# A scan kernel with experts: one softmax for two chunks, and two experts' up projections in nine of twelve rounds

### What does this kernel compute?

```python
def _combine(left, right, W):
    q = left.reshape(B, T, LANES, hd)            # LANES = 4, hd = 64
    k = right.reshape(B, T, LANES, hd)
    v = ((left + right) @ W).reshape(B, T, LANES, hd)
    scores = jnp.einsum('btld,btmd->btlm', q, k) * hd ** (-0.5)
    att = jax.nn.softmax(scores, axis=-1)
    z = jnp.einsum('btlm,btmd->btld', att, v)
    z = _rms_norm(z) / denom                     # denom = 1, 2, 3, 4 by lane
    return left + z.reshape(B, T, C)

def _pscan2(x, W, identity):                     # 12 steps, d = 1, 2, ... 2048
    while d < T:
        shifted = jnp.concatenate([ident, x[:, :-d]], axis=1)
        x = _combine(shifted, x, W)
        d *= 2

q = _pscan2(x @ W_up.T, U @ Vt, identity)        # U, Vt from svd(W_scan_raw)
Y = q * (x @ W_v.T) @ W_proj.T
# experts: 2 shared, 16 routed (top 4 by softmax), E_DIM = 128
shared = einsum('tse,she->th', gelu(up_s), shared_down)
routed = einsum('tre,rhe->th', gelu(up_r) * gate[:, :, None], routed_down)
x = x + Y + shared + routed
```

### What was edited?

The score, its maximum, exps, sums and inverses get tiles with room for two chunks, and the maximum, shift, exp, sum, inverse and shares are done once in every second round, for chunks u+2 and u+3 together. The score products are made for chunk u+4 in place of u+3, and GpSimd's differences (rel) for u+5. Two experts' up projections are done in each round whose number modulo 4 is not 3; gelu and gating follow a round later and the down projection two rounds later, except that the last two experts' down projections close round 11. The exp stands ahead of the gelus in rounds 1, 5, 9 and behind them in 3, 7, 11. The values of the tokens pass through hidden[1] and no longer through exp_x, and the experts' sum is added in round 0 of the next body. The prologue is laid out anew for this.

```diff
-        score = [nb(f"score{j}", [P, GL, LANES]) for j in range(2)]
-        s_max = [nb(f"s_max{j}", [P, GL]) for j in range(2)]
-        s_exp = [nb(f"s_exp{j}", [P, GL, LANES]) for j in range(2)]
-        s_sum = [nb(f"s_sum{j}", [P, GL]) for j in range(2)]
-        s_inv = [nb(f"s_inv{j}", [P, GL]) for j in range(2)]
+        score = nb("score", [P, 2, GL, LANES])
+        s_max = nb("s_max", [P, 2, GL])
+        s_exp = nb("s_exp", [P, 2, GL, LANES])
+        s_sum = nb("s_sum", [P, 2, GL])
+        s_inv = nb("s_inv", [P, 2, GL])
...
-        hidden = [nb(f"hidden{j}", [P, TOK]) for j in range(4)]
+        hidden = [nb(f"hidden{j}", [P, 2, TOK]) for j in range(2)]
+        v_out = hidden[1][:, :, :].rearrange("p h (g c) -> p (h g) c", c=C)
...
-        EXPERT_ROUNDS = UNROLL - 2
+        UP_ROUNDS = [u for u in range(UNROLL) if u % 4 != 3]
+        assert 2 * len(UP_ROUNDS) == N_EXP
 
         def experts_of(u):
 
-            return range(u * N_EXP // EXPERT_ROUNDS, (u + 1) * N_EXP // EXPERT_ROUNDS) if 0 <= u < EXPERT_ROUNDS else range(0)
+            return range(2 * UP_ROUNDS.index(u), 2 * UP_ROUNDS.index(u) + 2) if u in UP_ROUNDS else range(0)
 
         def hidden_of(e):
 
-            u = next(u for u in range(EXPERT_ROUNDS) if e in experts_of(u))
-            return hidden[2 * (u % 2) + e - experts_of(u).start]
+            return hidden[UP_ROUNDS[e // 2] % 2][:, e % 2, :]
+
+        def softmax_of(i, u):
+
+            return UNROLL // 2 * i + (u + 1) // 2
...
-                        if u == LEFTS - 1 and not first:
+                        if u == LEFTS:
+                            sp.wait_ge(v_copied, i + 1)
+                            stand(sp, "sp")
+                            sp.dma_start(v_dram[:, bass.ds(i * G, G), :], v_out).then_inc(v_stored, 16)
+                        if u == LEFTS + 1 and not first:
                             sp.wait_ge(part_ready, i + 1)
                             stand(sp, "sp")
                             sp.dma_start(part_dram[:, bass.ds((i - 1) * G, G), :], exp_x[:, :, :]).then_inc(part_stored, 16)
-                        if u == LEFTS + 1:
-                            sp.wait_ge(v_copied, i + 1)
-                            stand(sp, "sp")
-                            sp.dma_start(v_dram[:, bass.ds(i * G, G), :], exp_x[:, :, :]).then_inc(v_stored, 16)
                         if u == LEFTS + 2:
-                            sp.wait_ge(v_stored, 16 * i + 16)
+                            if not first:
+                                sp.wait_ge(part_stored, 16 * i)
                             stand(sp, "sp")
                             sp.dma_start(exp_x[:, :, :], x_slots[:, bass.ds(i * G, G), :]).then_inc(ex_loaded, 16)
-                        for e in experts_of(u - 2):
+                        for e in (*experts_of(u - 2), *(experts_of(u - 1) if u == UNROLL - 1 else ())):
...
-                        pool.wait_ge(prod_ready, UNROLL * i + u + 4)
                     if not last or u + 4 < UNROLL:
+                        pool.wait_ge(prod_ready, UNROLL * i + u + 5)
                         add_sides(i, u + 4)
-                    if not last or u + 2 < UNROLL:
-                        pool.wait_ge(share_ready, UNROLL * i + u + 3)
-                    if not last or u + 4 < UNROLL:
-                        relate(i, u + 4)
+                    if u % 2 and (not last or u + 2 < UNROLL):
+                        pool.wait_ge(share_ready, softmax_of(i, u + 2) + 1)
+                    if not u % 2 and (not last or u + 4 < UNROLL):
+                        pool.wait_ge(score_raw, UNROLL * i + u + 5)
+                    if not last or u + 5 < UNROLL:
+                        relate(i, u + 5)
...
                         turn(i, u + 4, 0)
                     for e in experts_of(u):
                         up(i, e)
+                    if u == UNROLL - 1:
+                        for e in experts_of(u - 1):
+                            down(i, e)
...
                 def exp(i, u):
-                    act.wait_ge(score_shifted, UNROLL * i + u + 1)
-                    nc.scalar.activation(s_exp[u % 2][:, :, :], s_exp[u % 2][:, :, :], ACT.Exp, scale=HD ** -0.5).then_inc(score_exp, 1)
+                    act.wait_ge(score_shifted, softmax_of(i, u) + 1)
+                    nc.scalar.activation(s_exp[:, :, :, :], s_exp[:, :, :, :], ACT.Exp, scale=HD ** -0.5).then_inc(score_exp, 1)
...
                 def copy_values(i):
-                    act.wait_ge(part_stored, 16 * i + 16)
+                    act.wait_ge(y_ready, i + 1)
                     act.wait_ge(v_formed, i + 1)
                     for h in range(2):
-                        ins = nc.scalar.copy(exp_x[:, 2 * h:2 * h + 2, :].rearrange("p g c -> p (g c)"), ps[H[h]][:, :])
+                        ins = nc.scalar.copy(hidden[1][:, h, :], ps[H[h]][:, :])
                     ins.then_inc(v_copied, 1)
 
                 def gelu(i, e):
                     act.wait_ge(up_ready, N_EXP * i + e + 1)
-                    to = hidden_of(e)[:, :] if e < N_SHARED else ps[H[e % 2]][:, :]
+                    if UP_ROUNDS[e // 2] == 1:
+                        act.wait_ge(v_stored, 16 * i + 16)
+                    to = hidden_of(e) if e < N_SHARED else ps[H[e % 2]][:, :]
                     nc.scalar.activation(to, ps[H[e % 2]][:, :], ACT.Gelu).then_inc(hidden_ready, 1)
 
                 def a_round(i, u, last):
 
-                    if u % 2 and (not last or u + 2 < UNROLL):
+                    if u % 4 == 1:
                         exp(i, u + 2)
                     for e in experts_of(u - 1):
                         gelu(i, e)
-                    if not u % 2 and (not last or u + 2 < UNROLL):
+                    if u % 4 == 3 and (not last or u + 2 < UNROLL):
                         exp(i, u + 2)
                     if not last or u + 3 < UNROLL:
                         copy_turned(i, u + 3, 1)
-                    if not last or u + 3 < UNROLL:
-                        sum_scores(i, u + 3)
+                    if not last or u + 4 < UNROLL:
+                        sum_scores(i, u + 4)
...
-                def products_for_dve(i, u, last=False):
+                def products_for_dve(i, u, start=False):
                     n = UNROLL * i + u
-                    if u == 1 and isinstance(i, int) and not last:
+                    if start and u > 1:
                         dve.wait_ge(score_raw, n)
                     else:
-                        wait_past(dve, z_ready, n - 1)
+                        wait_past(dve, z_ready, u if start else n - 2)
                     products(prod, 0, G - ACT_TILES, u).then_inc(prod_ready, 1)
...
-                def largest(i, u):
-                    n = UNROLL * i + u
+                def largest(i, u, alone=False):
+                    n = UNROLL * i + u + (0 if alone else 1)
                     dve.wait_ge(score_raw, n + 1)
                     dve.wait_ge(score_act, n + 1)
-                    nc.vector.tensor_reduce(s_max[u % 2][:, :], score[u % 2][:, :, :], AX_X, ALU.max).then_inc(score_max, 1)
+                    nc.vector.tensor_reduce(s_max[:, :, :], score[:, :, :, :], AX_X, ALU.max).then_inc(score_max, 1)
 
                 def shift(i, u):
 
-                    dve.wait_ge(score_max, UNROLL * i + u + 1)
-                    nc.vector.tensor_tensor(s_exp[u % 2][:, :, :], score[u % 2][:, :, :], s_max[u % 2][:, :].unsqueeze(2).broadcast_to([P, GL, LANES]),
+                    dve.wait_ge(score_max, softmax_of(i, u) + 1)
+                    nc.vector.tensor_tensor(s_exp[:, :, :, :], score[:, :, :, :], s_max[:, :, :].unsqueeze(3).broadcast_to([P, 2, GL, LANES]),
                                             ALU.subtract).then_inc(score_shifted, 1)
 
                 def sum_exps(i, u):
-                    dve.wait_ge(score_exp, UNROLL * i + u + 1)
-                    nc.vector.tensor_reduce(s_sum[u % 2][:, :], s_exp[u % 2][:, :, :], AX_X, ALU.add).then_inc(exp_sum, 1)
+                    dve.wait_ge(score_exp, softmax_of(i, u) + 1)
+                    nc.vector.tensor_reduce(s_sum[:, :, :], s_exp[:, :, :, :], AX_X, ALU.add).then_inc(exp_sum, 1)
 
                 def invert_sums(i, u):
-                    dve.wait_ge(exp_sum, UNROLL * i + u + 1)
-                    nc.vector.reciprocal(s_inv[u % 2][:, :], s_sum[u % 2][:, :]).then_inc(sum_inverted, 1)
+                    dve.wait_ge(exp_sum, softmax_of(i, u) + 1)
+                    nc.vector.reciprocal(s_inv[:, :, :], s_sum[:, :, :]).then_inc(sum_inverted, 1)
 
                 def take_shares(i, u):
-                    dve.wait_ge(sum_inverted, UNROLL * i + u + 1)
-                    a = s_exp[u % 2][:, :, 1:LANES]
-                    nc.vector.tensor_tensor(a, a, s_inv[u % 2][:, :].unsqueeze(2).broadcast_to([P, GL, MD]),
+                    dve.wait_ge(sum_inverted, softmax_of(i, u) + 1)
+                    a = s_exp[:, :, :, 1:LANES]
```

(116 more changed lines are left out.)

### What did one profiled run look like?

The page is one execution under the profiler, slowest core; times in us unless marked ns, Lnnn a source line. Parts: engine busy times, 40 slices in busy tenths (PEclk is TensorE's granted clock), DMA queues, the critical chain, the costliest instruction groups (busy, mean ns, idle before and its releaser), DMA issues. The chain is left out here.

```text
span 3123.8 us, 58140 instructions
## 1 busy us (share of the span) xinstructions
PE 2725.4 (87%) x11920; PEld 2089.5 (67%) x11920; DVE 2875.8 (92%) x3609; ACT 2742.7 (88%) x15215; POOL 1928.1 (62%) x813
## 2 busy tenths in 40 slices
PE   6996898989898889989898989888998989898967
PEld 5885676766666666667676666666666666666656
DVE  4776999999999999999999999999999999999932
ACT  1222999999999999999999999999999999999951
POOL 0002667667676767676666666676766666666643
PEclk9998999999999999999999999999999999999989
DMA  5554334334343434343434344433434343434326
GB/s 159 157 154 108 92 95 129 101 115 115 108 122 106 123 96 127 90 132 97 126 101 117 112 113 117 112 118 101 122 95 128 98 128 99 122 108 120 97 95 239
DMA packets 129329, 366.56 MB, mean 117 GB/s; under 512 B 19761, under 2 KB 24129, under 8 KB 129089
## 3 DMA queue, kind: packets, MB, share of 16 engines
q1 hardware_dynamic: 123968, 347.17, 39.0%
q10 hardware_dynamic: 5120, 17.30, 1.4%
HBM read 216.02 MB, written 148.37 MB: 117 GB/s over the span
## 5 line engine op out<-in xcount | busy, mean ns | idle before, releaser
L692 POOL TENSOR_TENSOR r_rms<-ms,neg_half 128x16 f32<-128x16 f32 x192 | 654.8, 3411 | 418.7 <-ACT z_sq L886 418.7
L893 ACT ACTIVATE z<-z,r_rms 128x64 f32<-128x64 f32 x3072 | 753.1, 339 | 6.0 <-POOL r_rms L692 6.0
L886 ACT ACTIVATE z_sq<-z 128x65 bf16<-128x65 f32 x3072 | 741.3, 256 | 0.0
L782 PE MATMUL ps<-w_scan,both_t 128*128 128x256 f32 x3072 | 697.9, 380 | 0.7 <-ACT both_t L858 0.7
L1014 DVE TENSOR_TENSOR prod<-ps,s_exp 128x1536 f32<-128x1536 f32 x384 | 657.0, 1752 | 12.5 <-PE ps L782 6.5
L782 PEld LDWEIGHTS ps<-w_scan,both_t 128*128 128x128 f32 x3072 | 587.2, 191 | 82.0 <-ACT both_t L858 1.1
L886 ACT ACTIVATION_READ_ACCUMULATOR z_sq<-z 128x1 f32 x3072 | 611.1, 199 | 0.0
L804 PE MATMUL ps<-exp_xt,up_t 128*128 128x512 f32 x1152 | 549.8, 620 | 23.1 <-ACT exp_x L900 21.8
L866 ACT ACTIVATE prod_act<-prod_act 128x64 f32<-128x64 f32 x2304 | 553.1, 248 | 13.3 <-DVE prod_act L947 13.3
L701 POOL TENSOR_TENSOR both<-left,X 128x1024 f32<-128x1024 f32 x192 | 453.0, 2359 | 132.6 <-issue 81.8
L817 PE MATMUL ps<-down_t,hidden 128*128 128x256 f32 x2304 | 523.4, 379 | 0.0
(11 more groups left out here) (115 smaller groups left out, 3295.1 us busy)
## 6 DMA issues: line engine op xcount, KB each, us to landing
state<-X SPq DMA_DIRECT2D x404, 256.0 KB, 3.2
left<-state SPq DMA_DIRECT2D x384, 256.0 KB, 3.8
gate_all<-gate_dram SPq DMA_DIRECT2D x256, 256.0 KB, 4.2
xb<-in_L_attn_x_dram SPq DMA_DIRECT2D x16, 512.0 KB, 3.5
state<-ident_rows SPq DMA_DIRECT2D x16, 512.0 KB, 4.2
xnt_dram<-xn_t ACTq DMA_DIRECT2D x16, 512.0 KB, 3.6
exp_xt<-xnt_dram SPq DMA_DIRECT2D x16, 512.0 KB, 4.4
v_dram<-exp_x SPq DMA_DIRECT2D x16, 512.0 KB, 4.5
```

The source lines that it names most:

```text
L692: pool.tensor_tensor(r_rms[u % 2][:, :], ms[u % 2][:, :], neg_half[:, :], ALU.pow).then_inc(rms_ready, 1)
L782: mm = pe.matmul(ps[V_BANKS[t // 2]][:, (t % 2) * C:(t % 2 + 1) * C], both_t[u % 3][:, k, t * P:(t + 1) * P], w_scan[:, k, :], start=(k == ...
L886: ins = nc.scalar.activation(z_sq[:, j, :], z[u % 2][:, j, :], ACT.Square, scale=(1 + j % LANES) * HD ** -0.5, accum_out=ms[u % 2][:, j:j ...
L893: ins = nc.scalar.activation(z[u % 2][:, j, 0:HD], z[u % 2][:, j, 0:HD], ACT.Copy, scale=r_rms[u % 2][:, j:j + 1])
```

### How long did it take before?

| quantity | value |
|---|---|
| time, median of 3 runs | 3125.02 us (3124.7 to 3133.63) |
| profiled execution | 3125.64 us, span 3123.8 us |
| VectorE (DVE) busy | 2875.8 us, 92% |
| ScalarE (ACT) busy | 2742.7 us, 88% |
| TensorE matmul (PE) busy | 2725.4 us, 87% |
| GpSimd (POOL) busy | 1928.1 us, 62% |
| mean granted TensorE clock | 0.964 of full speed |

### What was expected?

VectorE was taken to bound the scan once ScalarE had slack: about 53 us from 96 pairs of chunks plus 5 us of idle time, so 3125 - 58 = 3067 us, 3035 to 3098 in 8 of 10 cases.

### What happened to the run time?

Run time went down by 1.1%.

The changed kernel takes 3094.15 us (median of 4 runs, 3092.02 to 3094.82) against 3125.95 us before (4 runs): ratio 0.9894, 95% interval 0.9882 to 0.9906, so 1.1% or about 32 us faster. Its profiled execution took 3094.82 us with a span of 3093.0 us.

What follows compares the result with a forecast made beforehand.

Steps and rivals of the forecast that it cites:

- VectorE decides: In the scan, VectorE and ScalarE are full together; once ScalarE has slack, VectorE's work sets the time, about 53 us less.
- the three operations behind the score sums: On VectorE, from the sum of exps to the next weighing: 0.81 us goes in every second round, less a drain.
- the largest score hides behind the weighing: On VectorE, the reduction sits between the weighing's end and the add behind it; taking it away saves nothing.
- the doubled operations cost about 0.3 us: On VectorE, five operations grow by up to 64 elements, 0.07 us each, together about 0.3 us per pair of chunks.
- six loads per body would be left of ten: On ScalarE, exp and gelu alternate in three blocks per body of twelve rounds; fewer table loads save 82 us there.
- the price of the operations taken away: On VectorE, 0.8 us plus 0.1 us for the shift per pair of chunks; net of doubling 0.5 to 0.6 us.
- a drain of up to 0.1 us: On VectorE, subtracted from the 0.81 us saved between the sum of exps and the next weighing.
- The shift, counted at 0.1 us: On VectorE, taking the softmax shift out of every second round saves 0.1 us, given as an estimate.
- idle time falling by 5 us: VectorE's 7.75 us of idle per 1000 may lose a quarter, 5 us in the sum.
- The way to a slower kernel: VectorE waits 1.5 us in each of 48 four-round cycles and 1 us in 16 bodies: 88 us lost, 3155 us; slower 0.04.
- ScalarE then has slack: In the scan, ScalarE loses 82 us of table loads and some us of exps, so it no longer limits.

### Why was the prediction right, and where its sum was wrong?

The forecast was 3067 us, 3035 to 3098, faster with a chance of 0.90. The kernel took 3094.15 us: faster, inside the range and near its upper end, with 32 us won where 58 were expected.

**The main cause.** VectorE's list sets the scan's round, and the softmax for two chunks takes three small operations off its critical stretch in every second round. From the start of the score sums to the next weighing VectorE needed, in rounds without gate multiplications, 3.28 us before; after, 2.68 us without softmax and 3.46 us with the doubled one. With two gate multiplications it was 4.31 us before and is 3.67 and 4.53 us after. With a sum, an inverse and a multiplication of the old size put back in the rounds without softmax the kernel took 3201.72 us, 107 us more (58 us for the operations, most of the rest for the multiplication waiting for GpSimd). The fewer table loads of ScalarE (95 in the scan, 159 before) are the condition for it: with four loads put back per body the changed kernel took 3149.56 us and was slower than before. They aren't the limit themselves: with all of them gone (copies in place of gelus) it took 3086.91 us, 7 us less. What either half of the change would have brought to the kernel before by itself was not run.

**What was right.** That VectorE decides; that the three operations behind the score sums count; that the largest score hides behind the weighing (with a largest and a shift put back in the rounds without softmax the kernel took 3177.47 us, but VectorE's rounds kept their length to 0.1 us per body of twelve: the rest was a wait of about 6.5 us for code at each of 13 turns of its loop); that the doubled operations cost about 0.3 us (a round without gating went from 13.07 to 13.36 us in the mean); and that six loads per body would be left of ten.

**The step that missed: the price of the operations taken away, 0.8 + 0.1 us per pair with a drain of up to 0.1 us.** In a round without gating the drain (here: the gap that opens when an operation has to wait for the end of the one ahead) is larger. Before, the sum of exps started 0.08 us before the score sums ended (1512.16 against 1509.69 + 2.55 = 1512.24 us), since it didn't depend on them; after, the weighing starts 0.13 us behind their end, since it writes over what they read. So 0.60 us is saved and not 0.71 to 0.81. The 0.81 us were read in such a round, but three of the six rounds that lose their softmax have two gate multiplications between the sum and the inverse, and there the three operations cost less to begin with: 4.31 - 3.67 = 0.64 us is saved. The shift, counted at 0.1 us, saves nothing: from the pairs' add to the lanes' add pass 1.07 us with the shift between them (1517.36 to 1518.43, before) and 1.07 us without (1661.71 to 1662.78, after), because the second add waits for the first. Net 0.60 - 0.29 = 0.31 us per pair, times 96 pairs: 30 us, where the prediction had 53.

**The step that missed with it: idle time falling by 5 us.** VectorE's idle time rose, from 7.75 to 14.69 us per 1000: waits for its own last operation that small independent ones used to fill now stand open. Busy time was no measure of the slack either way, since VectorE's waits for GpSimd are recorded as busy.

**What the prediction didn't have.** Four things, which partly cancel. VectorE's add of the pairs waits for GpSimd's add of the new state; that was 43 us before and is 28 us after, a gain of 15 us. The GpSimd part of it the change made worse: the differences are now taken for a chunk whose address has to be worked out behind the wait, 0.76 us from release to start in place of 0.29. With that address worked out ahead the kernel took 3082.5 us, another 12 us less. And the new prologue and first body take 6 us longer. Steady state: 168.97 - 166.39 = 2.58 us per body, 36 us in 14 bodies; less 6 us at the start makes 30, and the two spans differ by 3123.8 - 3093.0 = 30.8 us. Of the 2.58 us, 1.9 are the softmax (6 x 0.31) and 0.9 the waits for GpSimd (15.0 / 16), less 0.4 for a wait that is new: the first weighing of a body now stands right behind the turn of VectorE's loop and waits 0.41 us, where the experts' add used to be. That makes 2.4; 0.2 us aren't attributed.

**The way to a slower kernel** was given as VectorE waiting for ScalarE or TensorE in the cycle of four rounds. In the 14 bodies of the loop no such wait is in the trace, and the only one of VectorE above 0.3 us is that of the turn. The last body has one of 9.82 us for ScalarE's gelu, near the end where the experts' work is packed; the last body is some 7 us longer than before, and the projection behind it waits that much less, so the sum doesn't show it. But ScalarE's lateness does reach VectorE throughout, by way of GpSimd and inside operations that count as busy. Two more loads per body cost 23 us, of which 21.5 us are in the pairs' add; four cost 55 us, of which 52 are in that add and in the shift. "ScalarE then has slack" was thus true only for the amount of work that the change left it. That the time came out inside the range is in part luck: the three operations gave 30 us of the 53 expected, and the 15 us less of waiting for GpSimd, which no term of the sum had, made up for a part.

### What carries over to other kernels?

A small operation is worth what the stretch between its neighbours shrinks by, and not what it is busy for: taken from between two dependent operations it saves nothing, and behind a long one it saves its time less the drain that it used to cover. Where one instruction's mean duration differs between kernels (here 0.945 us undisturbed, 1.168 before, 1.090 after), look for what another engine does at that moment: the waiting may be inside the busy time, and an engine with 39% of its time free can be what costs. When look-ahead is shifted by one step, see which registers and addresses fell behind a wait.

### What did the runs show of the hardware?

- A VectorE add with two SBUF inputs that begins during a GpSimd add ends about 0.82 us after that add ends, in both kernels; alone it takes 0.95 us. A shift of 0.28 us became 2.26 us in this way, with the GpSimd add itself at 2.91 in place of 2.18 us. The weighing, whose values lie in PSUM, kept 1.75 us in all runs, though GpSimd worked beside it in nearly every round.
- GpSimd's differences started 0.76 us after their release where the address of their chunk was new in the round, and 0.29 us after it where it had been used before the wait: 0.47 us.
- Two small operations more in six of twelve rounds made VectorE wait about 6.45 us in place of 0.41 at each of 13 turns of its loop, with 5 packets on the instruction queue during the wait and 65 more in all; three more in the same rounds did not. What decides it wasn't found.
